# First phase with squares and running sums one step later and T1 stored once; tail with the gate's chain first and the early tile's exponential one row later

**Profile.** The page is one execution under the profiler, slowest core; times in us unless marked ns, Lnnn a source line. Parts: engine busy times, 40 slices in busy tenths (PEclk is TensorE's granted clock), DMA queues, the critical chain, the costliest instruction groups (busy, mean ns, idle before and its releaser), DMA issues.

```text
span 1986.0 us, 24922 instructions
## 1 busy us (share of the span) xinstructions
PE 1938.8 (98%) x8682; PEld 1579.0 (80%) x8682; DVE 1256.6 (63%) x1653; ACT 696.4 (35%) x1057; POOL 388.2 (20%) x275
## 2 busy tenths in 40 slices
PE   8999999999999999999999999999999999999997
PEld 6777877888888888888888887777788888888885
DVE  5675688555457846546773743677566677666675
ACT  3322333333234333323333422445343233323322
POOL 2210123020012202002210100120343322233231
PEclk9989999999999999999999999999999999999999
DMA  7656777552367745146774425666887777777795
GB/s 268 222 190 237 257 261 265 168 174 74 117 203 236 226 150 177 56 147 210 234 226 135 165 85 180 229 196 223 282 276 260 248 231 237 228 240 239 236 379 220
DMA packets 196354, 416.56 MB, mean 210 GB/s; under 512 B 26821, under 2 KB 27845, under 8 KB 196103
## 3 DMA queue, kind: packets, MB, share of 16 engines
q1 hardware_dynamic: 150726, 325.83, 50.7%
q10 hardware_dynamic: 45504, 89.15, 11.8%
HBM read 317.37 MB, written 97.52 MB: 209 GB/s over the span
## 4 chain that ended last, share of the span: by engine, by line
PE 82%; DVE 6%; issue 4%; DMA 2%; ACT 2%; SPq 1%; POOL 1%; ACTq 0%; DVEq 0%; POOLq 0%
PE bank L1772 17%; PE bank L1773 17%; PE bank L1774 17%; PE bank L1810 6%; PE bank L1811 6%; PE bank L1812 6%; PE bank L1917 1%; PE bank L1919 1%; PE bank L1918 1%; PE bank L1828 1%; PE bank L1827 1%; PE bank L1712 1%; PE bank L1713 1%; PE bank L1700 1%; DVE sums L1338 1%
## 5 line engine op out<-in xcount | busy, mean ns | idle before, releaser
L1772 PE MATMUL bank<-xop,wsp 128*128 128x512 f32 x1792 | 710.5, 396 | 16.4 <-DVE wsp L1229 8.3
L1773 PE MATMUL bank<-xop,wsp 128*128 128x512 f32 x1792 | 701.8, 392 | 0.0
L1774 PE MATMUL bank<-xop,wsp 128*128 128x512 f32 x1792 | 701.0, 391 | 0.0
L1772 PEld LDWEIGHTS bank<-xop,wsp 128*128 128x128 f32 x1792 | 338.6, 189 | 101.0 <-DVE xop L1229 9.0
L1773 PEld LDWEIGHTS bank<-xop,wsp 128*128 128x128 f32 x1792 | 338.6, 189 | 74.2 <-issue 3.8
L1774 PEld LDWEIGHTS bank<-xop,wsp 128*128 128x128 f32 x1792 | 338.1, 189 | 72.5
L1229 DVE TENSOR_TENSOR wsp<-wraw,wsp 128x1024 fp32r<-128x1024 f32 x184 | 236.9, 1288 | 122.1 <-ACT wsp L852 121.9
L852 ACT ACTIVATE wsp<-wraw 128x1024 fp32r<-128x1024 f32 x184 | 193.9, 1054 | 207.2 <-PE bank L1774 172.7
L833 POOL TENSOR_TENSOR r_h<-r_h,r_x 128x512 f32<-128x512 f32 x128 | 175.3, 1370 | 370.7 <-DMA r_h<-h_dram 327.9
L939 ACT ACTIVATE stage<-stage 128x512 f32<-128x512 f32 x128 | 80.9, 632 | 403.3 <-DVE stage L1324 403.3
L1338 DVE TENSOR_TENSOR sums<-sums,stage 128x1024 f32<-128x1024 f32 x116 | 154.4, 1331 | 90.4 <-ACT stage L939 90.3
(11 more groups left out here) (169 smaller groups left out, 1953.3 us busy)
## 6 DMA issues: line engine op xcount, KB each, us to landing
wraw<-in_w SPq DMA_DIRECT2D x131, 512.0 KB, 3.8
xraw<-in_x SPq DMA_DIRECT2D x248, 256.0 KB, 4.3
wraw<-t_dram SPq DMA_DIRECT2D x80, 512.0 KB, 3.6
h_dram<-stage ACTq DMA_DIRECT2D x128, 256.0 KB, 3.9
hraw<-h_dram SPq DMA_DIRECT2D x128, 256.0 KB, 4.1
r_x<-in_x SPq DMA_DIRECT2D x128, 256.0 KB, 4.4
r_h<-h_dram SPq DMA_DIRECT2D x128, 256.0 KB, 3.5
out<-o_st ACTq DMA_DIRECT2D x96, 256.0 KB, 3.9
```

Of the source, the lines that this page charges most:

```text
L1772: pe.matmul(ps, wsp[:, slot, 0, f], x_hi(i), start=(k == 0), stop=False)
L1773: pe.matmul(ps, wsp[:, slot, 0, f], x_lo(i), start=False, stop=False)
L1774: last = pe.matmul(ps, wsp[:, slot, 1, f], x_hi(i), start=False, stop=(k == HT - 1))
```

**Starting point.**

| what | value |
| --- | --- |
| time, median of 3 (lowest to highest) | 1991.33 us (1990.09 to 1993.81) |
| profiled execution: its time, its span | 1987.83 us, 1986.0 us |
| TensorE matmuls, busy | 1938.8 us, 98% |
| VectorE, ScalarE, GpSimd busy | 1256.6, 696.4, 388.2 us |
| TensorE busy from 400 to 1200 us | 800 of 800 us, granted clock 1.00 |
| TensorE busy from 0 to 100, 100 to 200, 200 to 300 us | 89.7, 92.2, 95.7 us |
| DMA | 416.56 MB, 210 GB/s in the mean |

**Computes.**

```python
h = x @ base_weight.T + base_bias + (x @ A[ids].T) @ B[ids].T
query = h @ Wq.T
router = (query @ Wr.T) @ (aux_keys @ Wr.T).T / sqrt(48) + log_rel
top = top_k(router, 8)
w = softmax(query . aux_keys[top] / sqrt(64) + log_rel[top])
aux = (w @ aux_values[top]) @ Wvd.T @ Wvu.T
norm = log1p(var(h)); norm = norm / (mean(norm) + 1e-6)     # mean over all tokens
learned = gelu(h @ Wu1.T + bu1) @ Wu2.T + bu2
u = clip(0.5 * norm + 2.5 * sigmoid(learned), 0, 5)
gate = sigmoid(gate_w1 * clip((u - 0.5) / 1.5, 0, 1) + gate_bias)
gate = where(gate < 0.05, 0, gate)
out = x + h + gate * aux
```

**Modification.** ScalarE squares and stores tile g - 2 where it did tile g - 1, and does so earlier in its tile; VectorE adds the sums of tile g - 2 at the end of tile g, just before it finishes tile g - 1, and the adapter's matmul of a tile comes two steps later. T1 is stored to DRAM from its first making by ScalarE's queue, so that its second making falls away and M5 reads it from DRAM in the first pair too; T2 waits for that store. T4 is made two tiles earlier. The statistics have two segments a pair instead of three. At the phase boundary the last statistics and the chain of the mean come four or more steps later. In the tail VectorE sums the gelu rows before any output row, the gate follows at once, ScalarE applies it to two of the four attention tiles, the second half of the turned weights of batch 7 has a buffer of its own, GpSimd's additions for batch 6 start once the gate is applied, and the stores of batch 6 come ahead of those of batch 7. The exponential and the scaling of an early attention tile move from the last row of one batch to the first rows of the next.

```diff
         T2_AT = dict(zip((8, 10, 12, 13, 14, 15, 16, 17), range(HT)))
-        T4_AT = {18 + o: o for o in range(HT)}
+        T4_AT = {16 + o: o for o in range(HT)}
         T3_AT = {M7 * HT - 3 + o: o for o in range(HT)}
-        T1B_AT = {M5 * HT - 3 + o: o for o in range(HT)}
...
+
+        def wt_place(b, half):
+            return wt_end if b == NB - 1 and half == 1 else wt_sp
+
         def z_bank(b, half):
...
         BY_DVE = 9
-        TAIL6 = (0, 1, 9, 10, 11, 2, 12, 3, 13, 4, 14, 15, 5, 6, 7, 8)
+        TAIL6 = (0, 9, 10, 1, 2, 11, 12, 3, 13, 4, 14, 5, 15, 6, 7, 8)
...
                         src = w[o, :, 0:WT]
-                    elif q == M3 or (p == 0 and q == M5):
+                    elif q == M3:
                         src = w[HT + o, :, WT:2 * WT]
                     else:
-                        if p == 0:
+                        if q == M5:
+                            sp.wait_ge(t_moved[o], 32)
+                        elif p == 0:
                             wait_stored(sp, "t4", o)
...
             def store6(o):
-                sp.wait_ge(last6_ready, o + 1)
+                if o < BY_DVE:
+                    sp.wait_ge(last6_ready, o + 1)
+                else:
+                    sp.wait_ge(pool6_ready, o - BY_DVE + 1)
                 sp.dma_start(out[NB - 2, o], r67[o][:, 0, :]).then_inc(last_out, 16)
...
-            for o in range(BY_DVE):
+            for o in (0, 1, 2, 9, 3, 10, 11, 4, 12, 5, 13, 6, 14, 7, 15, 8):
                 store6(o)
-            for o in range(0, KT, 2):
+            for o in range(KT):
                 store7(o)
-                store7(o + 1)
-                if BY_DVE + o // 2 < KT:
-                    store6(BY_DVE + o // 2)
             for i in range(4):
...
             pool.wait_ge(r_ready, STEPS)
-            pool.wait_ge(zl_ready, NB * (TT // 2))
+            pool.wait_ge(wgt_ready, len(SEQ) + TT // 2)
             for j in range(KT - BY_DVE):
                 o = BY_DVE + j
-                pool.wait_ge(last6_ready, o)
                 pool.wait_ge(r67_in[o // 4], 4 * 16)
                 pool.wait_ge(ev_ready, j + 1)
-                pool.tensor_tensor(r67[o][:, 0, :], evacuated(j), r67[o][:, 0, :], ADD).then_inc(last6_ready, 1)
+                pool.tensor_tensor(r67[o][:, 0, :], evacuated(j), r67[o][:, 0, :], ADD).then_inc(pool6_ready, 1)
...
                         act.wait_ge(t_ready, t_count("t3", o))
-                    if p == 0 and q == M5:
-                        act.wait_ge(t_ready, t_count("t1b", o))
                     src = w_raw("tile", g)
                 to_hi(wsp[:, g % NW, 0, :], src).then_inc(wh_ready, 1)
-                if p == 0 and q in (M7, M5):
-                    act.dma_start(t_dram[T3 if q == M7 else T1, o], src).then_inc(t_out[W_PLACE["tile", g] % NWR], 16)
+                if p == 0 and q == M7:
+                    act.dma_start(t_dram[T3, o], src).then_inc(t_out[W_PLACE["tile", g] % NWR], 16)
+
+            def store_t1(o):
+                act.wait_ge(t_ready, t_count("t1", o))
+                act.dma_start(t_dram[T1, o], t_res[:, o, :]).then_inc(t_moved[o], 16)
...
                     split_w_hi(g + 2)
+                if g > 1 and tile_of(g - 2)[1] in H_PRODUCTS:
+                    square_and_store(g - 2)
+                if g - 1 in T1_AT:
+                    store_t1(T1_AT[g - 1])
                 if g - 1 in T4_AT:
...
                         h_hi(o - HT + 2)
-                if g > 0 and tile_of(g - 1)[1] in H_PRODUCTS:
-                    square_and_store(g - 1)
+            square_and_store(TILES - 2)
+            split_wu_hi(7)
             square_and_store(TILES - 1)
-            split_wu_hi(7)
...
+            def gated_by_act(t):
+                act.wait_ge(a7_in, 16 * TT)
+                act.wait_ge(gate_step, GATE_STEPS * NB)
+                act.activation(att[:, t, :], att[:, t, :], ACT.Copy, scale=gt[:, EARLY % 2, t:t + 1]).then_inc(gated_act, 1)
+
             def wt_hi(i):
...
                 act.wait_ge(wt_done, i + 1)
-                if t % 2 == 0:
+                if t % 2 == 0 and i < NB * TT - 2:
                     wait(act, z_done, b * (TT // 2) + t // 2)
-                to_hi(wt_sp[:, 0, :, t % 2, :], turn_bank(i)[:].rearrange("p (s t) -> p s t", s=TT)).then_inc(wth_ready, 1)
+                to_hi(wt_place(b, t // 2)[:, 0, :, t % 2, :], turn_bank(i)[:].rearrange("p (s t) -> p s t", s=TT)).then_inc(wth_ready, 1)
...
                         exp_tile(POS[b, MASK_AT[k]])
-                    if k == KT - 1 and early_tile(c) is not None:
-                        exp_tile(POS[EARLY, early_tile(c)])
-                    if k == 2 and early_tile(c - 1) is not None:
+                    if k == 1 and early_tile(c - 1) is not None:
+                        exp_tile(POS[EARLY, early_tile(c - 1)])
+                    if k == 4 and early_tile(c - 1) is not None:
                         store_a7(early_tile(c - 1))
...
                 gelu(b, m)
-            store_step(STEPS - 1)
             evacuate(0)
             evacuate(1)
+            store_step(STEPS - 1)
             sigmoid_learned(b)
+            sigmoid_gate(b)
             evacuate(2)
-            sigmoid_gate(b)
-            evacuate(3)
-            evacuate(4)
+            gated_by_act(1)
+            gated_by_act(3)
             wt_hi(i)
             wt_hi(i + 1)
-            evacuate(5)
+            evacuate(3)
             wt_hi(i + 2)
             wt_hi(i + 3)
+            evacuate(4)
             z_hi(b, 0)
+            z_hi(b, 1)
+            evacuate(5)
             evacuate(6)
-            z_hi(b, 1)
...
             def make_t3(o):
                 g = M7 * HT + o
-                wait_w(dve, "tile", g)
-                dve.wait_ge(t_ready, t_count("t2", o))
-                dve.tensor_tensor(w_raw("tile", g), w_raw("tile", g), t_res[:, o, :], SUB).then_inc(t_ready, 1)
-
-            def make_t1_again(o):
-                g = M5 * HT + o
                 wait_w(dve, "tile", g)
                 dve.wait_ge(t_ready, t_count("t2", o))
                 dve.tensor_tensor(w_raw("tile", g), w_raw("tile", g), t_res[:, o, :], SUB).then_inc(t_ready, 1)
...
                 n = h_index(p, q, o)
-                seg = 3 * p + SEGMENT[q]
+                seg = segment(p, q)
                 into = sums[:, seg % 2, :, :]
                 dve.wait_ge(sq_ready, n + 1)
-                if o == 0 and q != M5:
+                if o == 0 and q in (M2, M4):
                     wait(dve, stats_done, seg - 1)
...
                         h_lo(o - HT + 2)
+                if g > 1 and tile_of(g - 2)[1] in H_PRODUCTS:
+                    add_sums(g - 2)
                 if g > 0 and tile_of(g - 1)[1] in H_PRODUCTS:
...
                     h7_lo(k)
-                    if k == 2:
-                        copy_stats(3 * NPAIR - 1)
+                    if k == 6:
+                        copy_stats(NB - 1)
                     if k in (3, 5):
                         split_wvu_lo((k - 3) // 2)
-                    if k == 4:
+                    if k == 7:
                         variances()
-                    if k == 7:
+                    if k == 10:
                         sum_of_logs()
-                    if k == 9:
+                    if k == 14:
                         mean_of_logs()
...
                         query_lo(b)
-                    if k == 1 and early_tile(c - 1) is not None:
+                    if k == 2 and early_tile(c - 1) is not None:
                         normalise(POS[EARLY, early_tile(c - 1)])
...
             b, i = NB - 1, (NB - 1) * TT
+            for m in range(FT):
+                gelu_sum(b, m)
             add_out(NAUX - 1)
             add_last6(0)
-            gelu_sum(b, 0)
-            gelu_sum(b, 1)
+            clipped(b)
             add_last6(1)
-            gelu_sum(b, 2)
-            gelu_sum(b, 3)
+            gate(b)
+            gated(0)
+            gated(2)
             add_last6(2)
-            clipped(b)
-            add_last6(3)
-            gate(b)
-            for t in range(TT):
-                gated(t)
-            add_last6(4)
             wt_lo(i)
             wt_lo(i + 1)
-            add_last6(5)
             wt_lo(i + 2)
             wt_lo(i + 3)
+            add_last6(3)
             z_lo(b, 0)
-            add_last6(6)
+            add_last6(4)
             z_lo(b, 1)
-            add_last6(7)
-            add_last6(8)
+            for o in range(5, BY_DVE):
+                add_last6(o)
             for o in range(KT):
...
                         lora_a_step(p, q, k)
+                    if k == 5 and g > 0 and tile_of(g - 1)[1] in H_PRODUCTS:
+                        lora_b(g - 1)
                     if k == 3:
-                        if g > 0 and tile_of(g - 1)[1] in H_PRODUCTS:
-                            lora_b(g - 1)
                         if g in VALUES_AT:
...
                 else:
```

(93 more changed lines are left out.)

**Estimate beforehand.** TensorE, busy 98% of the span, was taken as the bound; 10 (first pair) - 1 (T1 stores) + 4 (boundary) + 8 (tail) + 1 (exponential) = 22 us, so 1991.3 - 22 = 1969 us, with 1960 to 1983 holding 8 times in 10.

**Effect.** New time over old: 0.9848, so faster.

The changed kernel takes 1959.04 us (median of 4, 1958.85 to 1966.48) beside 1990.71 us for the kernel before in the same series: a ratio of 0.9848, 95% interval 0.9826 to 0.9870, or 30 us by the ratio. The profiled execution after spans 1957.1 us, 28.9 us less than before.

What follows compares the result with a forecast made beforehand.

Steps and rivals of the forecast that it cites:

- TensorE sets the time, so only its idle and slow stretches can give time: Whole kernel: TensorE, busy 98% of the span, bounds it; only stretches where it idles or runs at lower clock give time.
- The first pair gives back 10 us through VectorE: First phase, first pair: squaring ahead and dropping eight subtractions recover 10 us of 8.8 us idling and 6.9 us slow clock.
- Dropping the second making of T1 is worth its share: First pair: dropping eight 128x1024 VectorE subtractions, about 1.23 us each, contributes to the 10 us expected back.
- The stores of T1 cost 1 us, at worst 16: First tiles: storing T1 adds 4 MB to a busy DMA stretch, minus 1 us; eight delaying stores would cost 16 us.
- the bad case: First loads delayed by T1 stores, VectorE's lag turned into waiting for data: 1999 us; chance of slower 0.03.
- The phase boundary gives 4 us: From 1360 to 1400 us: 4.1 us idling and 3.6 us slow clock; statistics pass four steps later gives 4 us back.
- The early tile's exponential gives 1 us: Early attention tile: moving its exponential later gives 1 us.
- The tail gives 8 us: Kernel's end: earlier gate, separate place for turned weights, earlier batch 6 stores; 4 us idling, 1 clock, 3 drain: 8.

**Why the prediction was right in direction and too small in size.**

The main cause of the 30 us is VectorE's program in the first phase. (M1, M2, M6, M7, M4, M5 and M3, in this order, are the seven products of each of the four pairs of batches, with eight tiles each; T1 to T4 are differences of weights that VectorE makes in the first pair.) In the first pair's M2 each running sum waited 1.07 us for ScalarE's square, and with it VectorE finished a tile every 6.3 to 7.6 us, where TensorE needs 5.7 us for one. VectorE came to M6 late: TensorE waited 3.7 us there for an operand, and its granted clock over the 54.5 us of M6 was 0.91 in the mean; without that lag, in the later pairs, M6 takes 45.6 us. Making squares and running sums, the adapter's matmul and the statistics passes later, without the other parts, took the kernel from 1989.1 to 1968.8 us (ratio 0.9901, 0.9882 to 0.9919), the largest single part; over the kernel VectorE's wait for the squares falls from 90.3 us before the change to 1.1 us after the whole of it. How the 20 us divide among these moves is not shown.

The tail alone is worth 9 us (0.9957), the merged statistics alone 9 us (0.9955), and the earlier T4 takes 6 to 7 back: with T4 at its old place the changed kernel took 1951.99 instead of 1959.04 us. 20 + 9 + 9 less 7 is 31, but this leaves out some 3 us that the traces show at the phase boundary and in the early tile's exponential, so the parts overlap: M6 of the first pair is 8.8 us shorter with the later squares alone, 3.8 us with the merged statistics alone, and 10.7 us with both (and T1 stored).

The steps one by one:

- *TensorE sets the time, so only its idle and slow stretches can give time.* Half right, and this was the step that missed most. TensorE's own work can also shrink. The change merges three statistics segments a pair into two and so drops four passes of sixteen one-column matmuls (as the trace counts them); the forecast had no term for them, though TensorE's matmul count in the trace falls from 8682 to 8618. M6 of pairs 2, 3 and 4, where TensorE never idles, is 1.85 us shorter each: 5.55 of the 7 us that lie between the forecast's 22 us and the 28.9 us of the traces. With the first pair's pass put at the same that makes 7.4 us; alone they measured 9 us. On the size, the Trainium skill's page "TensorE: Matmul & The Clock Gate", section "LDWEIGHTS (loading the stationary operand)", has a weight load take its columns divided by 1.2 in ns, which makes an estimate of 107 ns for 128 columns. The trace agrees in size: a pass takes 1.70 us, 106 ns for each matmul of one column with its weight load; that the load sets this pace is not shown by it.
- *The first pair gives back 10 us through VectorE.* The mechanism was right, and that the traces show 10.3 us there is in part luck. The stalls that the forecast had read off came to 15.7 us, idle and slow clock together; the later squares, sums and adapter's matmul alone recover 16.6 us of trace time in the first pair (359.5 to 342.9 us), and the dropped statistics pass adds to that. Against it M7 grew from 51.2 to 57.1 us through a move that the forecast passed over, the next step. The wait for the square was also not 1.07 us in every tile: in M5 it was 0.5 us in seven of eight rounds, and TensorE's 5.8 us of waiting there all stood at the adapter's matmul, whose later place had no term either.
- *What the forecast passed over: T4 two tiles earlier.* It was in the diff and had no term. T2, T4 and the first tiles of M7 share three weight buffers, and an entry of T4 must be loaded, subtracted and stored before its buffer can take the next load. With T4 from tile 16 on, the last T2 waits 5.1 us for its load, T4 and T3 then wait behind it, and TensorE waits 7.0 us in M7 where it waited 2.8 us before, at clock 0.83 in that stretch. Two runs show the move as the cause: undoing it in the changed kernel cuts M6 plus M7 from 104.2 to 97.6 us and the time from 1959.0 to 1952.0 us; adding it to the kernel with later squares lifts them from 97.7 to 109.3 us and the time from 1968.8 to 1981.2 us. That the buffers are the link is read from the waits; no run had a fourth buffer.
- *Dropping the second making of T1 is worth its share.* It is worth 4 us alone (0.9979, 0.9968 to 0.9991): M5 falls from 53.9 to 45.6 us, but M1, M6 and M7 of the first pair are 2.9 us longer in sum. The later squares alone already bring M5 to 46.1, so beside them it adds 0.5 us there. Either of the two runs has all or nearly all of the stall in M5 gone; the gains don't add.
- *The stores of T1 cost 1 us, at worst 16.* Not shown: the first M1 took 51.3 to 53.0 us over the runs with and without them, and M1 and M2 together grew by 0.7 us in the changed kernel. The 16 us of the bad case did not come. Whether the stores can delay single loads stays open: in the profiled execution of the changed kernel with T4 at its old place, M2 took 55.0 us instead of 50.7, with TensorE waiting 2.8 us.
- *The phase boundary gives 4 us.* 2.9 us came, over the last M3 and the first two batches of the second phase (180.1 to 177.2 us), and not as forecast. 1.3 us of it lie in M3, which is as short, 47.90 us, with only the later squares, sums and adapter's matmul: there TensorE's wait of 1.3 us at the adapter's matmul is gone. The other 1.6 us stand out from noise: the two batches take 128.9 and 129.3 us in the two kernels with the later boundary and 130.4 to 132.2 us in the six without. The 3.1 us wait at the statistics pass is gone, but TensorE now waits for other work of VectorE (2.5 and 2.0 us), so that from 1360 to 1400 us it idles as long as before. What got better is the clock, 0.96 instead of 0.91: by length times missing clock, an estimate of 2 us.
- *The early tile's exponential gives 1 us.* Rounds 2 to 5 of the second phase, counted from 0, take 1.6 us less in sum, and the four waits for the gelu, 2.2 us in all, are no longer in TensorE's list. The five other kernels that leave the exponential where it was take 289.6 us for these rounds as the kernel before does, the changed kernel 288.0 us. No run had this part alone.
- *The tail gives 8 us.* 8.7 us in the trace (5.5 to the last matmul, 3.2 of drain), 9 us measured alone. Right in mechanism and size.

The waits of TensorE from 1360 to 1400 us, before and then after, for the boundary:

```profile
PE bank L1725 <- DVE sums L1338: 3.1, 1, 3.1
PE bank L1810 <- DVE stage L1324: 1.1, 1, 1.1
```
```profile
PE bank L1842 <- DVE h_sp L1257: 2.5, 1, 2.5
PE bank L1817 <- DVE stage L1346: 2.0, 1, 2.0
```

**What to carry to other kernels.**

When one engine is busy nearly all the time, count its instructions in the diff as well as its waits: the work that a change drops from it is worth its full time wherever that engine never waits. A cross-engine wait of one microsecond in each round costs nothing while its engine has slack (in pairs 2 and 3 here TensorE never idled), and begins to cost once the round is longer than the bound engine's tile; then one of several cuts can remove the whole stall, as in M5 here, and their gains don't add. And give every line of a diff a term: moving one user of a short ring of buffers by two tiles took back 6 to 7 us, about a fifth of the 36 us that this change gives without the move.

**What the hardware showed beside this.**

VectorE's subtraction or sum of two SBUF operands, 128x1024, takes 1.21 to 1.23 us when no GpSimd addition runs in the same time (all 232 such cases among the weight splits and running sums after the change), and up to 2.36 us beside one. Here is such a case, GpSimd's operation and VectorE's:

```profile
107.16 1.59 POOL L807 TENSOR_TENSOR xraw<-xraw,v_t 128x512 f32<-128x512 f32 x1 [1.77 <-DMA xraw<-in_x]
```
```profile
107.53 2.30 DVE L1360 TENSOR_TENSOR sums<-sums,stage 128x1024 f32<-128x1024 f32 x1
109.76 0.74 DVE L1346 SCALAR_TENSOR_TENSOR stage<-bank,bias_sb,u_t 128x512 f32<-128x512 f32 x1
```

VectorE's operation starts while GpSimd's runs and ends 1.1 us late. The finishing of h, with one operand in PSUM, never took over 0.753 us, also in its 36 cases beside a GpSimd addition. The Trainium skill's page "SBUF — State Buffer", section "Who interferes with whom", says that a VectorE instruction with two SBUF inputs contends with a GpSimd instruction that reads SBUF, over ports that are locked for one of the two; the trace agrees, by 1.1 us here. Such overlaps also lengthened VectorE's rounds in the first pair's M2 before the change, where four operations on weights took 2.3 instead of 1.2 us, which the forecast did not count and the change leaves in place.
